# Tanh of u moved to slot 16 ahead of z's second half, and dt's second half projected in slot 23

### Which function is being tuned?

```python
xz = out @ in_proj_w.T
x_branch, z_branch = jnp.split(xz, 2, axis=-1)         # 256 channels each
x_conv = conv_b
for k in range(D_CONV):                                # 4 taps
    x_conv = x_conv + xp[:, k:k + L, :] * conv_w[:, k]
x_conv = _silu(x_conv)                                 # u
x_dbl = x_conv @ x_proj_w.T                            # dt_low, B_ssm, C_ssm
dt = jax.nn.softplus(dt_low @ dt_proj_w.T + dt_proj_b)
A = -jnp.exp(A_log)
# for each t: h = exp(dt_t * A) * h + (dt_t * u_t) * B_t ; y_t = h . C_t
y = _selective_scan(x_conv, dt, A, B_ssm, C_ssm, D)
y = y * _silu(z_branch)
out = y @ out_proj_w.T + residual
...
x = x + 0.5 * _L0_ffn_ref(_layernorm(x), ...)
x = x + _L0_attn_ref(_layernorm(x), ...)
x = x + 0.5 * _L0_ffn_ref(_layernorm(x), ...)
```

### Which lines change?

Two slot numbers differ. The table load and the tanh of u's two halves move on ScalarE from slot 17, where they stood behind the copy of z's second half, to slot 16, behind the copy of u's second half. The projection of dt's second half on TensorE, and the two reads of its bank on ScalarE (`ab` and `rl`), move from slot 24 to slot 23. On ScalarE they come at the end of the slot, behind the split of dt's first half (`hi_dt`).

```diff
-        Y_Z, Y_TANH, Y_SILU, Y_XP = (15, 17), (17, 18), (18, NT - 1), 19
-        Y_DT, Y_EX, Y_LG, Y_TM, Y_HI = (20, 24), (20, 25), (21, 27), (22, 28), (23, 29)
+        Y_Z, Y_TANH, Y_SILU, Y_XP = (15, 17), (16, 18), (18, NT - 1), 19
+        Y_DT, Y_EX, Y_LG, Y_TM, Y_HI = (20, 23), (20, 25), (21, 27), (22, 28), (23, 29)
```

### Where does the old version spend its time?

One profiled execution on the slowest core, in us unless ns is written; L12 is line 12 of the kernel. 1 busy time (PEld: TensorE's weight loads), 2 busy tenths in 40 slices (PEclk: granted clock), 3 DMA queues, 4 the chain that ended last, 5 costly groups with the idle time before them and its releaser, 6 DMA issues. The chain is left out here.

```text
span 870.9 us, 8715 instructions
## 1 busy us (share of the span) xinstructions
PE 722.3 (83%) x2360; PEld 318.8 (37%) x2360; DVE 697.2 (80%) x1286; ACT 498.8 (57%) x958; POOL 442.4 (51%) x406
## 2 busy tenths in 40 slices
PE   1864789888899988998999888997899789867957
PEld 1321334244334443343434443443335343322322
DVE  1443697799789997899789997899789978999852
ACT  1338365646576557656676648655766657543412
POOL 0000254764567454755476456745566547766500
PEclk9977788689899979998899989999999999976969
DMA  4303400330034103430054003420243004202103
GB/s 151 110 1 91 114 0 19 95 94 1 0 135 142 39 1 111 125 82 0 16 176 125 0 1 135 133 49 1 99 120 86 0 16 130 61 0 59 40 13 110
DMA packets 32977, 58.41 MB, mean 67 GB/s; under 512 B 6080, under 2 KB 15520, under 8 KB 32928
## 3 DMA queue, kind: packets, MB, share of 16 engines
q1 hardware_dynamic: 31776, 56.15, 21.9%
q10 hardware_dynamic: 1152, 1.70, 0.6%
HBM read 38.70 MB, written 2.36 MB: 47 GB/s over the span
## 5 line engine op out<-in xcount | busy, mean ns | idle before, releaser
L1364 POOL TENSOR_TENSOR pS<-hS,Crep 128x512 f32<-128x512 f32 x256 | 332.9, 1301 | 286.2 <-DVE hS L1042 285.6
L1042 DVE TENSOR_TENSOR_SCAN hS<-aS,pU 128x512 f32<-128x512 f32 x256 | 309.6, 1210 | 0.0
L473 PE MATMUL pU<-stk,rep_sel 128*128 128x512 f32 x256 | 169.4, 662 | 51.5 <-DVE hS L1042 47.3
L721 ACT ACTIVATE aS<-pA,a_neg 128x512 f32<-128x512 f32 x256 | 173.7, 678 | 64.0 <-PE pA L464 62.1
L1034 DVE TENSOR_TENSOR pU<-pU,Brep 128x512 f32<-128x512 f32 x256 | 176.2, 688 | 14.8 <-PE pU L473 14.5
L464 PE MATMUL pA<-stk,rep_sel 128*128 128x512 f32 x256 | 115.5, 451 | 29.1 <-ACT aS L721 28.7
L473 PEld LDWEIGHTS pU<-stk,rep_sel 128*128 128x128 f32 x256 | 53.8, 210 | 156.0 <-DVE hS L1042 95.7
L481 PE MATMUL pY<-pS,sum_sel 128*32 128x512 f32 x512 | 82.1, 719 | 0.0
L464 PEld LDWEIGHTS pA<-stk,rep_sel 128*128 128x128 f32 x256 | 54.5, 213 | 70.0 <-ACT aS L721 40.7
L434 PE MATMUL bank_x<-xnT_x,w1T 128*128 128x512 f32 x126 | 68.8, 629 | 10.0 <-ACT Crep L1009 10.0
L783 ACT ACTIVATE hid<-tS 128x512 f32<-128x512 f32 x56 | 35.4, 632 | 69.3 <-DVE tS L1154 61.7
(11 more groups left out here) (244 smaller groups left out, 1008.0 us busy)
## 6 DMA issues: line engine op xcount, KB each, us to landing
wbc<-w_dram SPq DMA_DIRECT2D x64, 512.0 KB, 4.9
stk<-lo SPq DMA_DIRECT2D x64, 128.0 KB, 2.7
stk<-hi_dt SPq DMA_DIRECT2D x32, 128.0 KB, 2.5
stk<-hi_du SPq DMA_DIRECT2D x32, 128.0 KB, 2.4
x_in<-in_x SPq DMA_DIRECT2D x8, 256.0 KB, 6.8
out<-x SPq DMA_DIRECT2D x7, 256.0 KB, 2.6
w1T<-in_w1T ACTq DMA_DIRECT2D x2, 256.0 KB, 3.8
w2T<-in_w2T ACTq DMA_DIRECT2D x2, 256.0 KB, 13.3
```

The lines of the kernel that those rows point to most:

```text
L473: pe.matmul(pU[g % 3][:], rep_sel[:, s, :], stk[1][h][:, q, :], start=True, stop=True).then_inc(durep_ok, 1)
L721: act.activation(aS[k % 4][:], pA[:], ACT.Exp, scale=a_neg[:, k:k + 1]).then_inc(dA_ok, 1)
L1042: dve.tensor_tensor_scan(hS[k % 4][:], aS[k % 4][:], pU[g % 3][:], 0.0, ALU.mult, ALU.add).then_inc(h_ok, 1)
L1364: pool.tensor_tensor(pS[k % 8][:], hS[k % 4][:], Crep[p][:], ALU.mult).then_inc(p_ok, 1)
```

### How fast was the old version?

| what | before |
|---|---|
| time, median of 3 runs (lowest to highest) | 875.86 us (872.1 to 878.84) |
| the profiled execution: time / span | 872.77 us / 870.9 us |
| TensorE matmul busy | 722.3 us (83%) |
| VectorE busy | 697.2 us (80%) |
| ScalarE busy | 498.8 us (57%) |
| GpSimd busy | 442.4 us (51%) |
| mean granted TensorE clock, share of full speed | 0.902 |

### What happened to the run time?

The edit saved 1.5% of the run time.

| | before | after |
|---|---|---|
| median of 6 runs each, interleaved (lowest to highest) | 876.91 us (870.52 to 878.84) | 863.0 us (861.2 to 864.87) |
| ratio, 95% interval | | 0.985 (0.9815 to 0.9885) |
| profiled execution: time / span | 872.77 / 870.9 us | 861.2 / 859.3 us |
| mean granted TensorE clock | 0.902 | 0.908 |

What follows compares the result with a forecast made beforehand. VectorE's scan (80% busy) paces the kernel, with nearly full ScalarE limiting the gain. From 875.86 us, 6 us for the tanh edit and zero for dt's projection gave 869.5 us as stated, range 859 to 879.

Steps and rivals of the forecast that it cites:

- The ceiling of 2.4 us a batch in slot 18: Slot 18: u's tanh ends earlier, so VectorE's u product starts 2.4 us earlier; over seven batches at most 17 us.
- About 0.85 us a batch survives, 7 x 0.85 = 6 us: Slots 16 to 22, tanh edit: ScalarE, nearly full to slot 22, gains only 1.24 us idle time, less some 0.4.
- the 0.4 us that was allowed for: Part of ScalarE's 1.24 us gain expected to return as a wait for slot 21's replication and weight rows.
- I count zero: Slots 23 to 25: dt's projection saves 1.12 us, lost to TensorE's similar wait for slot 24's exponential behind two reads.
- The stated way to the other side: Later exponentials of slots 17 and 24 hold TensorE some 1 us more per batch than they give back: 882 us.

### Why the direction was right and the gain was twice the forecast

**The cause.** The change took about 13 us off (ratio 0.985, interval 0.9815 to 0.9885). More than half of it is TensorE's granted clock, the rest the new order of work. Five extra products a batch, which nothing uses, held the clock up in slots 10 to 24 of both kernels (a slot is one scan of 128x512 on VectorE, a batch has 32). The kernel before then took 857.3 us and the changed one 851.3 us, so 6.0 us are left, and the other 7 us are there only while the clock is left to fall. That the extra products act through the clock and not through something else is argued from the windows: they add work, take none away, and the stretches shorten only where the clock had been low or work behind it had been late.

Even the 6 us are not all order of work. The profiled executions of the two filled kernels lie 6.3 us apart from first to last scan. Of these 2.45 us are in slots 16 to 24 of the seven batches (the earlier tanh) and 1.7 us in slots 24 to 28 of batches 2 to 7 (the earlier projection of dt). Another 2.8 us lie in two stretches that no extra product reached: slots 24 to 28 of the first batch, 8.88 us at a clock of 0.57 and 7.37 at 0.67, and slots 0 to 10 of the eighth, 24.72 us at 0.69 and 23.41 at 0.75. At full clock the two edits are thus seen to save about 4 us.

As for the 7 us: without the extra products the kernel before had the clock down to 0.70 to 0.76 in slots 19 to 22 in five of seven batches, and slots 22 to 24 took 7.58 to 7.68 us instead of 6.85 in four of them. The changed kernel was nowhere under 0.94 in slots 19 to 22, but in two batches it took 8.6 us instead of 7.68 for slots 22 to 24. These falls come to 1 to 1.5 us between the two kernels. How the rest divides over single falls stays open. The profiled executions show 9.8 of the 13 us from first to last scan, and the kernel before was profiled in one of its quicker executions (872.8 us against a median of 876.9).

**The ceiling of 2.4 us a batch in slot 18.** Right. Between batches whose clock read 0.85 or 0.86 in slots 13 to 16, slots 16 to 19 went from 10.95 to 8.70 us, 2.25 us less, and VectorE's wait for the tanh of u fell from 24.2 to 7.3 us. With the clock held in both it was 1.92 us in five batches and 2.25 in two.

**"About 0.85 us a batch survives, 7 x 0.85 = 6 us", since ScalarE gains only its idle 1.24 us.** Right in its mechanism; the size holds only where the clock falls in slots 10 to 16. In such batches 2.25 us are won, 0.67 given back in slots 19 to 22 (5.79 to 6.46) and 0.83 in slots 22 to 24 (6.85 to 7.68), which leaves 0.75. With the clock held there, 0.31 to 0.37 us are left in each batch, 2.45 in all, under half of the forecast: more than the 0.4 us that was allowed for comes back as waits. So the 6.0 us between the two filled kernels match the forecast's 6 in part by luck: less from the tanh than forecast, and more from dt's projection and from two stretches at low clock. The idle 1.24 us did go, in all seven batches. That ScalarE is the limit in slots 19 to 22 was tested: with 0.80 us of its work in slot 18 left out (z's tanh cut short), slots 19 to 24 took 0.81 us less and the kernel 856.4 us. With the tanh edit alone the kernel took 8.7 us less than before (interval 5.9 to 11.4), more than 7 x 0.75 = 5.3, in line with a share of the clock. A slip beside it: 875.86 less 6 is 869.9, not 869.5.

**"I count zero" for dt's projection in slot 23.** Wrong, if small. The projection did fill TensorE's gap, and the exponential of slot 24 did come 1.14 us later, behind two reads that started 0.57 us apart (0.67 us each, they overlap by 0.10). But TensorE then waited only 0.30 us for it, not about 1.1. The forecast took the whole delay for a wait. Before the change that exponential ended at 541.51 and TensorE took up the next replication only at 543.11, with the projection ahead of it. Without the projection it comes earlier, but it still had some 0.8 us to spare, which the forecast left out. Slots 24 to 28 took 10.86 us instead of 11.15 in six batches, 0.29 us each, 1.7 us in all. The first batch took 0.7 us less, but with the clock low in both kernels (0.50 and 0.59), and with this edit alone it took no less than before (8.99 us against 8.88). With this edit alone the total (ratio 0.9978, interval 0.9939 to 1.0017) is not clear of noise; these windows are.

**The step that failed: TensorE's clock stands in no term of the sum.** The batch whose timeline was read is one of the two in which the clock held at 1.00 in slots 19 to 22. In the others it did not, and the row of clock digits on the page, which shows falls all along the span, was not used. The sum stood for about half of the gain. The Trainium skill, "TensorE: Matmul & The Clock Gate", Part 1, gives the array two clocks, 1.2 and 2.4 GHz, by how busy it has been; here the records show 0.5 and 1.0 of full speed and nothing between, and eight small products (L481) take 1.93 us at one and 1.06 us at the other. By that rule a stall of TensorE can cost more than its length. The trace agrees for five of the seven batches, where a low clock follows the stall of slot 18; in the other two the same stall (1.76 us) was followed by none.

**The stated way to the other side,** that the later exponentials hold TensorE for longer than is won, came out small. In slot 18 TensorE's wait for the exponential fell, from 1.76 to 0.98 us. In slot 20 it rose to 1.02 from 0.51 us or nothing, and dt's edit added 0.30. Over the span these waits rose from 28.7 to 30.5 us.

### What carries over to other kernels?

Read the granted clock of the stretch, in all repetitions, before pricing a stall: a wait in which TensorE has nothing to do can slow the work that follows, and that work may sit on the critical chain several slots later, where the clock reads full again. When an engine is full behind the gap, the gain of an earlier start is at most its idle time (here 0.3 to 0.75 us of 1.24); the rest comes back within a few slots. A later instruction costs a wait only beyond the time that its reader had to spare: here 0.30 us of a delay of 1.14. And work of a full engine is to be counted from start to start (0.57 us here), not by durations (0.67).

### What did the runs show of the hardware?

- Five products of 128x512 a batch that compute nothing of use made the kernel before 2.2% faster (857.3 us, ratio 0.9776), and the mean clock rose from 0.902 to 0.938 in the profiled executions. Two such products in slot 18 alone gave nothing that could be measured (ratio 0.998): in four of seven batches the clock fell a little later instead (0.90 in slots 19 to 22, 0.85 in slots 22 to 24).
- Executions of one kernel differ with the clock. In one series, eleven runs of the kernel before fell into two groups: four of 870.4 to 871.9 us at mean clocks of 0.905 to 0.916, and seven of 879.1 to 883.4 us at 0.893 to 0.905.
- A low clock in slots 19 to 22 is not seen in their own length: 5.79 us at 0.71 as at 1.00. It is paid in slots 22 to 24, 7.58 instead of 6.85 us.
- The table load took 1.28 us, as the Trainium skill has it in "ScalarE: Activation LUTs", section What ACT_TABLE_LOAD costs. The same section adds a drain of about 1.38 us to each switch of sets; here, in the fifth batch before the change, the copy before the load started at 522.89 and took 0.60 us, so it ended at 523.49; the load started at 523.51 and the tanh followed its end within 0.02 us, so the whole switch cost 1.3 us, and the measurement decides.
